# The last four tiles of a recommender kernel taken through its layers singly, slot numbers held in PSUM, and 36 single rows on ScalarE

### What does this kernel compute?

```python
deep_in = jnp.concatenate(embs + [price], axis=1)
h = jax.nn.relu(deep_in @ W1 + b1)          # 256
h = jax.nn.relu(h @ W2 + b2)                # 128
h = jax.nn.relu(h @ W3 + b3)                # 64
logit_deep = (h @ Wo + bo)[:, 0]
logit_dense = feat @ w_dense + b_dense
square_of_sum = jnp.square(feat @ fm_v)
sum_of_square = jnp.square(feat) @ jnp.square(fm_v)
logit_fm = 0.5 * jnp.sum(square_of_sum - sum_of_square, axis=1)
y = logit_dense + logit_fm + logit_deep
```

### Which lines change?

Three things. First, tiles 12 and 13, which were a pair, go through transposes, layers and last product as single steps like tiles 14 and 15, with a new order of the instructions of TensorE, ScalarE and VectorE from there on; their lookups stay a pair. The filler matmuls ahead of that pair go. Second, four temporaries of the slot numbers lie in banks of PSUM and no longer in SBUF. Third, ScalarE fetches 36 of the 128 single rows and SyncE 92; ScalarE's first five come ahead of its wait for the sums of the tables and no longer behind its first copy.

```diff
-SP_LOADED = 16
-ACT_LOADED = (8, 16, 8)
-
-ACT_ROWS = 32
-ACT_TURN = [(5, 4), (9, 5), (14, 5), (19, 5), (24, 5), (29, 3)]
+SP_LOADED = 23
+ACT_LOADED = (8, 16, 12)
+
+ACT_ROWS = 36
+ACT_TURN = [(5, 3), (8, 6), (14, 6), (20, 6), (26, 5), (31, 5)]
...
+STEPS = LAST_PAIR + PAIR + LONE
+STEP_SIZES = [PAIR] * LAST_PAIR + [1] * (PAIR + LONE)
+STEP_STARTS = [sum(STEP_SIZES[:k]) for k in range(STEPS)]
+ROW_LOADS = [2 * n - (k == STEPS - 1) for k, n in enumerate(STEP_SIZES)]
+STEP_GROUP = [min(k, LAST_PAIR) if k <= LAST_PAIR else k - 1 for k in range(STEPS)]
...
-        sneg = sb("sneg", [P, PAIR * P])
-        ssum = sb("ssum", [P, PAIR * P])
-        sclip = sb("sclip", [P, PAIR * P], i32)
         shigh = sb("shigh", [P, PAIR * P], i32)
-        sline = sb("sline", [P, PAIR * P])
...
+        sneg, ssum = (psH2[:, k * PAIR * P:(k + 1) * PAIR * P] for k in range(2))
+        sclip = psH3[:, 0:PAIR * P].bitcast(i32)
+        sline = psH3[:, PAIR * P:2 * PAIR * P]
...
+            fetch_rows(0, 5)
             act.wait_ge(tab_summed, 2)
             nc.scalar.copy(part[0][:, :], tab[:, :]).then_inc(part_ready, 1)
-            fetch_rows(0, 5)
             one_hot(1)
...
+                if g == LAST_PAIR - 1:
+                    xt_copy(LAST_PAIR)
                 h2_relu(g)
...
-            a, b, c = LAST_PAIR, LAST_PAIR + 1, LAST_PAIR + 2
-            xt_copy(a)
+            a, b, c, d = range(LAST_PAIR, STEPS)
+            h1_relu(a, 0)
             h3_relu(a - 1)
-            h1_relu(a, 0)
+            h2_relu(a)
             xt_copy(b)
-            h2_relu(a)
             h1_relu(b, 0)
+            h3_relu(a)
+            h2_relu(b)
             xt_copy(c)
-            h3_relu(a)
+            h3_relu(b)
             h1_relu(c, 0)
-            h2_relu(b)
+            xt_copy(d)
             h2_relu(c)
+            h1_relu(d, 0)
+            h2_relu(d)
...
                 if g == LAST_PAIR - 1:
                     lookups(GROUPS - 1, 0)
+                    transposes(LAST_PAIR)
                 layer2(g)
...
-            a, b, c = LAST_PAIR, LAST_PAIR + 1, LAST_PAIR + 2
-            keep_busy(psId, FILL_ROWS)
+            a, b, c, d = range(LAST_PAIR, STEPS)
+            layer1(a)
+            layer3(a - 1)
+            layer2(a)
+            layer4(a - 1)
             lone_bias(0)
             lone_bias(1)
-            transposes(a)
-            layer3(a - 1)
-            layer1(a)
-            layer4(a - 1)
             transposes(b)
-            layer2(a)
             layer1(b)
-            transposes(c)
             layer3(a)
-            layer1(c)
             layer2(b)
             layer4(a)
+            transposes(c)
+            layer3(b)
+            layer1(c)
+            layer4(b)
+            transposes(d)
             layer2(c)
+            layer1(d)
             layer3_by_token(0)
+            layer2(d)
             layer3_by_token(1)
```

More of the change, by code:

```diff
@@ L68 @@
 ROWS_TILE = TILES - 1
-ROWS_GROUP = GROUPS - 1
-ROW_LOADS = [2 * n - (g == ROWS_GROUP) for g, n in enumerate(SIZES)]
-SP_LOADED = 16
-ACT_LOADED = (8, 16, 8)
-ACT_ROWS = 32
-ACT_TURN = [(5, 4), (9, 5), (14, 5), (19, 5), (24, 5), (29, 3)]
+SP_LOADED = 23
+ACT_LOADED = (8, 16, 12)
+ACT_ROWS = 36
+ACT_TURN = [(5, 3), (8, 6), (14, 6), (20, 6), (26, 5), (31, 5)]
 FLAG_GROUP = 4
@@ L223, in rec_kernel @@
         h2 = sb("h2", [P, BATCH])
-        h3 = sb("h3", [2 * H3, GROUPS, P])
+        h3 = sb("h3", [2 * H3, STEPS - LONE, P])
         squares = sb("squares", [P, TILES, 3, E])
@@ L259, in h2_ps, with tokens @@
         def h2_ps(g):
-            return psH2Last if g == GROUPS - 1 else psH2
+            return psH2Last if g == STEPS - 1 else psH2
         def tiles(g):
             return slice(STARTS[g], STARTS[g] + SIZES[g])
-        def tokens(g):
-            return slice(STARTS[g] * P, (STARTS[g] + SIZES[g]) * P)
+        def tokens(k):
+            return slice(STEP_STARTS[k] * P, (STEP_STARTS[k] + STEP_SIZES[k]) * P)
         def brand_ps(g):
@@ L306, in rec_kernel @@
         zprice_ready = sem("zprice_ready")
-        rows_in = [sem(f"rows_in{g}") for g in range(GROUPS)]
+        rows_in = [sem(f"rows_in{k}") for k in range(STEPS)]
         looked_up = sem("looked_up")
@@ L367, in _ @@
                                     pattern=[[-1, P]], channel_multiplier=1).then_inc(ident_ready, 1)
-            for g in range(GROUPS):
-                for t in range(STARTS[g], STARTS[g] + SIZES[g]):
+            for k in range(STEPS):
+                for t in range(STEP_STARTS[k], STEP_STARTS[k] + STEP_SIZES[k]):
                     for f, table, at, run in ((0, user_rec, 0, REC), (1, item_rec, COL_ITEM, REC_RUN)):
@@ L378, in _ @@
                             in_offset=bass.IndirectOffsetOnAxis(ap=ridx[:, f, t:t + 1], axis=0),
-                        ).then_inc(rows_in[g], 16)
+                        ).then_inc(rows_in[k], 16)
             pool.wait_ge(flag_ready, 1)
@@ L416, in xt_copy @@
                 act.wait_ge(xt_done, g + 1)
-                nc.scalar.copy(XT[:, tokens(g)], psX[0:DEEP, 0:SIZES[g] * P]).then_inc(xt_ready, 1)
+                nc.scalar.copy(XT[:, tokens(g)], psX[0:DEEP, 0:STEP_SIZES[g] * P]).then_inc(xt_ready, 1)
             def h1_relu(g, c):
                 act.wait_ge(h1_done, 2 * g + c + 1)
-                nc.scalar.activation(h1[:, c, tokens(g)], psH1[c][:, 0:SIZES[g] * P], ACT.Relu,
+                nc.scalar.activation(h1[:, c, tokens(g)], psH1[c][:, 0:STEP_SIZES[g] * P], ACT.Relu,
                                      bias=par[:, PB1 + c:PB1 + c + 1]).then_inc((h1a_ready, h1b_ready)[c], 1)
@@ L425, in h2_relu @@
                 act.wait_ge(h2_done, g + 1)
-                nc.scalar.activation(h2[:, tokens(g)], h2_ps(g)[:, 0:SIZES[g] * P], ACT.Relu,
+                nc.scalar.activation(h2[:, tokens(g)], h2_ps(g)[:, 0:STEP_SIZES[g] * P], ACT.Relu,
                                      bias=par[:, PB2:PB2 + 1]).then_inc(h2_ready, 1)
@@ L430, in h3_relu @@
                 act.wait_ge(h3_done, g + 1)
-                n = SIZES[g] * H3
+                n = STEP_SIZES[g] * H3
                 nc.scalar.activation(h3[0:n, g, :], psH3[0:n, 0:P], ACT.Relu,
@@ L669, in h1b @@
                 dve.wait_ge(h1_done, 2 * g + 2)
-                nc.vector.tensor_scalar(h1[:, 1, tokens(g)], psH1[1][:, 0:SIZES[g] * P], par[:, PB1 + 1:PB1 + 2],
+                nc.vector.tensor_scalar(h1[:, 1, tokens(g)], psH1[1][:, 0:STEP_SIZES[g] * P], par[:, PB1 + 1:PB1 + 2],
                                         0.0, ALU.add, ALU.max).then_inc(h1b_ready, 1)
@@ L674, in tiles_of, with machine_sums @@
                 return slice(STARTS[groups[0]], STARTS[groups[-1]] + SIZES[groups[-1]])
-            def machine_sums(groups):
+            def machine_sums(groups, between=None):
                 ts = tiles_of(groups)
@@ L681, in machine_sums @@
                 dve.wait_ge(small_ready, 2 * (groups[-1] + 1))
-                for g in groups:
-                    dve.wait_ge(rows_in[g], ROW_LOADS[g] * 16)
-                    if g == ROWS_GROUP:
+                for k in [k for k in range(STEPS) if STEP_GROUP[k] in groups]:
+                    dve.wait_ge(rows_in[k], ROW_LOADS[k] * 16)
+                    if k == STEPS - 1:
                         dve.wait_ge(sp_rows_in, (P - ACT_ROWS) * 16)
@@ L689, in machine_sums @@
                                                  kept[:, ts, :].unsqueeze(3).to_broadcast([P, n, 2, MACH]), ALU.mult))
+                if between is not None:
+                    h1b(between)
                 dve.wait_ge(dve_done, m)
@@ L749, in _ @@
                     outside_found = dve.value_load(flag[0:1, 0:1])
-                if g in MACHINE_AFTER:
+                if g == LAST_PAIR - 1:
+                    m = machine_sums(MACHINE_AFTER[g])
+                    h1b(LAST_PAIR)
+                    m = machine_squares(MACHINE_AFTER[g], m)
+                    m = machine_fm(MACHINE_AFTER[g], m)
+                elif g in MACHINE_AFTER:
                     m = machine(MACHINE_AFTER[g])
@@ L754, in early_sums @@
             def early_sums():
-                dve.wait_ge(deep_done, GROUPS - LONE)
+                dve.wait_ge(deep_done, STEPS - LONE)
                 nc.vector.tensor_tensor(y[:, 0:EARLY_TILES], psY[:, 0:EARLY_TILES], sums[:, 0:EARLY_TILES], ALU.add)\
@@ L815, in _ @@
                 link(nc.vector.tensor_copy(lone_sums[:, :, 0], gfm[:, EARLY_TILES:]))
-                for g in range(LAST_PAIR, GROUPS):
-                    h1b(g)
+                for k in range(LAST_PAIR + 1, STEPS):
+                    h1b(k)
                 early_sums()
@@ L823, in _ @@
             with dve.Else():
-                m = machine_sums((a,))
-                h1b(a)
+                m = machine_sums((a,), STEPS - 3)
                 m = machine_squares((a,), m)
                 m = machine_fm((a,), m)
-                h1b(b)
+                h1b(STEPS - 2)
                 m = machine_sums((b, c))
```

(30 more changed lines are left out.)

### Where does the old version spend its time?

One profiled execution on the slowest core, in us unless ns is written; L12 is line 12 of the kernel. 1 busy time (PEld: TensorE's weight loads), 2 busy tenths in 40 slices (PEclk: granted clock), 3 DMA queues, 4 the chain that ended last, 5 costly groups with the idle time before them and its releaser, 6 DMA issues.

```text
span 50.7 us, 1487 instructions
## 1 busy us (share of the span) xinstructions
PE 45.6 (90%) x427; PEld 33.0 (65%) x427; DVE 34.8 (69%) x126; ACT 23.6 (46%) x68; POOL 30.5 (60%) x38
## 2 busy tenths in 40 slices
PE   0999999689999999999999999999999889989810
PEld 0333355456978667797798797895788458949700
DVE  2039969499977199999049979959707974968630
ACT  0194020797379707733633733641660645286400
POOL 4147777777777777777777777777777772000000
PEclk9999999999999999999999999999999999999998
DMA  0499722332222241223222222321332112100000
GB/s 0 55 169 380 228 15 14 16 14 15 26 16 14 16 16 19 20 16 22 30 14 16 13 17 15 17 14 11 19 28 15 14 14 21 8 0 0 0 0 13
DMA packets 2408, 1.71 MB, mean 34 GB/s; under 512 B 1264, under 2 KB 2144, under 8 KB 2400
## 3 DMA queue, kind: packets, MB, share of 16 engines
q0 software_dynamic: 992, 0.56, 19.4%
q10 hardware_dynamic: 496, 0.56, 4.1%
q1 hardware_dynamic: 912, 0.51, 4.0%
HBM read 1.61 MB, written 0.01 MB: 32 GB/s over the span
## 4 chain that ended last, share of the span: by engine, by line
PE 74%; DVE 8%; ACT 7%; issue 3%; ACTq 3%
PE psH L905 17%; PE psF L871 10%; PE psH L918 8%; PE psH L920 6%; PE psX L893 6%; PE psF L876 5%; PE psH L931 5%; PE psX L959 5%; ACTq L448 3%; PE psH L852 3%; ACT hot L405 3%; PE psId L852 2%; PE psId L959 2%; ACT h L426 2%; PE psH L939 2%
## 5 line engine op out<-in xcount | busy, mean ns | idle before, releaser
L376 POOL DMA_INDIRECT Z<-user_rec,ridx x16 | 15.5, 969 | 6.4 <-issue 4.6
L376 POOL DMA_INDIRECT Z<-item_rec,ridx x15 | 14.2, 944 | 4.6 <-issue 4.6
L905 PE MATMUL psH<-XT,w_sb 101*128 101x256 f32 (+1 forms) x36 | 9.1, 376 | 0.3 <-ACT XT L417 0.2
L426 ACT ACTIVATE h<-psH,facts_sb 128x256 f32<-128x256 f32 (+1 forms) x8 | 3.7, 459 | 8.4 <-PE psH L920 8.4
L871 PE MATMUL psF<-part,hot 125*128 125x100 bf16 x96 | 7.2, 208 | 0.1
L905 PEld LDWEIGHTS psH<-XT,w_sb 101*128 101x128 f32 x36 | 5.9, 190 | 2.1 <-issue 1.7
L670 DVE TENSOR_SCALAR h<-psH,facts_sb 128x256 f32<-128x256 f32 (+1 forms) x8 | 3.6, 451 | 5.2 <-PE psH L905 4.9
L959 PE MATMUL psX<-still 128*128 128x512 bf16 x16 | 6.0, 544 | 1.2 <-DVE still L511 1.2
L871 PEld LDWEIGHTS psF<-part,hot 125*128 125x128 bf16 x96 | 5.6, 101 | 1.1 <-ACT part L458 0.3
L421 ACT ACTIVATE h<-psH,facts_sb 128x256 f32<-128x256 f32 (+1 forms) x10 | 4.5, 451 | 2.3 <-PE psH L905 2.3
L876 PE MATMUL psF<-part,hot 124*128 124x53 bf16 x96 | 5.2, 188 | 0.0
(11 more groups left out here) (108 smaller groups left out, 71.4 us busy)
## 6 DMA issues: line engine op xcount, KB each, us to landing
Z<-item_rec SPq DMA_DIRECT2D x96, 0.1 KB
Z<-item_rec ACTq DMA_DIRECT2D x32, 0.1 KB
w_sb<-weights ACTq DMA_DIRECT2D x1, 352.0 KB, 4.5
emap<-spread SPq DMA_DIRECT2D x1, 256.0 KB, 3.5
Z<-user_rec,ridx POOLq DMA_INDIRECT x16, 3.3
Z<-item_rec,ridx POOLq DMA_INDIRECT x15, 2.8
tab<-tables ACTq DMA_DIRECT2D x1, 153.0 KB, 3.1
slot_sb<-slots SPq DMA_DIRECT2D x1, 128.5 KB, 2.5
```

What stands on the lines that cost most here:

```text
L376: pool.indirect_dma_start(out=Z[:, t, at:at + run], out_offset=None, in_=table, in_offset=bass.IndirectOffsetOnAxis(ap=ridx[:, f, t:t + 1] ...
L426: nc.scalar.activation(h2[:, tokens(g)], h2_ps(g)[:, 0:SIZES[g] * P], ACT.Relu, bias=par[:, PB2:PB2 + 1]).then_inc(h2_ready, 1)
L905: nc.tensor.matmul(psH1[c][:, 0:SIZES[g] * P], w1s[:, c * P:(c + 1) * P], XT[:, tokens(g)], start=True, stop=True).then_inc(h1_done, 1)
```

### What were the times without the change?

| | us |
|---|---|
| median of 3 runs | 57.96 |
| lowest and highest run | 52.55, 59.7 |
| the profiled execution, its own time | 52.55 |
| its span, first to last instruction | 50.7 |
| TensorE busy | 45.6 (90%) |
| VectorE busy | 34.8 (69%) |
| GpSimd busy | 30.5 (60%) |
| ScalarE busy | 23.6 (46%) |

### What did the forecast say?

The prediction took arriving rows to bound the kernel's end. The last transpose 0.3 to 0.6 us earlier and 0.3 us for the order behind it summed to 0.8 us off 52.55, or 51.8 us, between 50.5 and 57.5.

### What happened to the run time?

The change made the kernel slower: 63.14 us median (62.06 to 63.45, 4 runs) against 55.26 us (52.55 to 59.7, 4 runs); the ratio is 1.19, 95% interval 1.16 to 1.22. It compares the faster executions, 62.06 and 62.87 us against 52.55 and 52.56, since the kernel before has slower ones too, and those of 57.9 us and more whose clock is on record ran at a mean TensorE clock of 0.80 to 0.87.

A forecast was written before the change was run, and what follows sets the result against it.

The forecast's parts named there:

- Four rows fewer would end SyncE's stream 1.5 us sooner: SyncE's single rows: four fewer at 0.37 us each end its stream 1.5 us sooner, leaving GpSimd's stream as the limit.
- Single steps would put less foreign work between the last tile's steps, worth 0.3 us: Order behind the last transpose: single steps put less foreign work between the last tile's own steps, given 0.3 us.
- The way to be slower that the prediction named: Four single steps: shorter TensorE products, each with a wait behind; 0.5 us lost in each of two new steps, 53.6 us.
- The filler had no price: TensorE: catches up with the gathers later and runs filler while it waits; no time was given for removing filler.
- The end is bound by arriving rows: Kernel's end: last tile's rows complete at about 44.3 us; the last transpose moves 0.3 to 0.6 us earlier.
- Early rows cost nothing on ScalarE: ScalarE's first five rows, 1.83 us of issuing, cost nothing ahead of the table wait; lookups begin some 0.8 us sooner.
- Slot numbers in PSUM give up to 0.3 us: GpSimd's early gathers: two take 1.07 us where late ones take 0.94, so PSUM saves at most 0.3 us.

### Why was the prediction wrong?

**Four rows fewer would end SyncE's stream 1.5 us sooner.** This step failed, and it is the main cause. SyncE copies row numbers from SBUF into its registers with one load for each batch of rows, and issues no row meanwhile. The sum took 0.37 us for a row, an average that holds one load of 16 numbers, and gave the longer loads of 23 no term, as if they cost what loads of 16 do per number. With loads of 16 the changed kernel did issue its last row 1.5 us sooner, at 42.0 us (before 43.5); with loads of 23 it was 51.5. A load that begins at a multiple of four numbers (16 bytes) is cheap: 16 numbers took 1.2 us, 24 took 1.65. One that begins elsewhere took about 0.2 us for every number: 3.53 us for 16, 4.93 for 23. Batches of 23 begin at 36, 59, 82 and 105, so three of four loads cost 4.9 us, and the last transpose, forecast at 44.3 us, ran at 52.8. Put alone into the kernel before, loads of 23 made it 65.0 us (52.7 without). In the changed kernel loads of 16 gave 57.8 us and loads of 24 gave 58.4, against 63.1. The Trainium skill, "Runtime: NRT & Kernel Launch", Instruction fetch mechanics, gives about 200 ns a register for such loads, which that page describes as loads from HBM. The unaligned loads here, from SBUF, agree with (4.93 - 3.93) / 5 = 0.20 us a number between 18 and 23; the aligned ones don't: (1.65 - 1.2) / 8 = 0.06 us.

**Single steps would put less foreign work between the last tile's steps, worth 0.3 us.** This failed too, and it is the second cause. In the new order TensorE has, between the transposes of two tiles, products of the first to the fourth layer of other tiles, most of them behind a copy on ScalarE or VectorE. With short loads and fillers that held the clock at 1.0, the last transpose came at 47.35 us, 2.5 us later than before, and the trace shows no wait for its rows. From there to the last reduction's end it took 4.25 us, before 4.0, so the 0.3 us didn't appear there either (one small product had been moved in). The kernel took 55.6 us, and 53.8 with the old tail put back. The way to be slower that the prediction named, waits behind four single steps, was right; its price of 1 us was too low: 1.8 us with the clock held (55.6 against 53.8), and about 2 us more where it fell (57.8 us).

**The filler had no price.** The prediction speaks of filler only as what TensorE runs while it waits, and gave its removal no term. With short loads but no filler TensorE was busy 1.51, 1.64 and 1.55 us of the three 2 us stretches up to 44 us, the granted clock then fell to half, and 7 of 8 such executions (loads of 16 or 24) ran at a mean clock of 0.885 to 0.915, at 57.5 to 59.0 us. With eight fillers all four ran at full clock, at 55.6. The Trainium skill, "TensorE: Matmul & The Clock Gate", Part 1, says that activity releases the throttle and that the idle state is the throttled one; these runs agree. The kernel before, with its filler, falls into it too in some executions (57.9 us at 0.871).

**The end is bound by arriving rows.** The prediction let the last transpose wait for GpSimd's last gather, and counted 0.3 to 0.6 us for earlier rows. In the changed kernel it did wait for rows, but for SyncE's; the last gather's issue hardly moved (41.19 us before, 41.37 after). In the kernel before, the chain of work that ended last has no wait for rows there (start us, us, what):

```profile
44.33 0.45 PE psH L905 x4
44.78 0.09 issue
44.87 0.33 PE psX L893
```

TensorE's product for the tile ahead ended at 44.78 us, 0.09 us before the last transpose, so earlier rows alone could have moved it by no more than that.

**Early rows cost nothing on ScalarE.** Right: its first one-hot tile began at 8.14 us, 1.05 us sooner, and nothing of that reached the end.

**Slot numbers in PSUM give up to 0.3 us.** Not seen: one early gather took 0.94 us instead of 1.07, but another took 1.21, and with the changed kernel's early part the last gather began between 40.9 and 41.4 us in different runs. The kernel with the old tail and short loads took 1 us more than the one before (53.8 against 52.7 us). In the profiled execution that was the clock, at half from about 43 to 46.5 us; the two executions at clocks of 0.99 and 1.0 weren't traced, and some of the kernel before took as long (53.7 to 53.9 us), so whether anything is lost at full clock stays open.

In sum, by medians: 63.1 us as changed, 57.8 with loads of 16, 55.6 with fillers as well, 53.8 with the old tail in place of both, and 52.7 as before.

### What carries over to other kernels?

When a batch size changes, look at where each batch begins and not only at how many there are: a register load from SBUF that started off a multiple of four 4-byte numbers cost 0.2 us a number here. An engine that only issues transfers has no busy time in a profile, and still held 68% of the chain here. And before filler on TensorE is removed, check that the work put in its place leaves no more idle time than it did.

### What did the runs show of the hardware?

A register load on SyncE that begins at a multiple of four numbers took 0.95 us for 12, 1.2 for 16 and 1.65 for 24, but 1.38 for 14 and 2.04 for 23, where two and three numbers are left over behind the last whole four; one that doesn't begin there took 1.52 for 6, 2.73 for 12, 3.53 for 16 and 4.93 for 23. It fits that four aligned numbers are fetched at once, but no run shows how they are fetched. VectorE's steps on the slot numbers were not faster in PSUM: from the first to the end of the last they took 3.13 us (3.98 to 7.11), before 2.74 (3.97 to 6.71).
